# Graph attention: two of four chunks of a half weighted on ScalarE instead of one

## What was changed

`KV`, the number of chunks of a half that VectorE multiplies, goes from three to two. ScalarE multiplies the other two chunks, eight activations a half, and signals once after both. TensorE's wait for that signal moves from chunk 3 to chunk 2, since it is written as `k == KV`.

```diff
-    KV = HK - 1
+    KV = HK - 2
...
                             for h in range(2):
                                 act.wait_ge(w_ready, after(8 * t + 4 * h + 3))
-                                for n in range(H):
-                                    last = act.activation(msg[h][:, KV, n, 0:HD], rows[u][:, h * HK + KV, n * HD:(n + 1) * HD],
-                                                          ACT.Copy, scale=msg[h][:, KV, n, HD:])
+                                for k in range(KV, HK):
+                                    for n in range(H):
+                                        last = act.activation(msg[h][:, k, n, 0:HD], rows[u][:, h * HK + k, n * HD:(n + 1) * HD],
+                                                              ACT.Copy, scale=msg[h][:, k, n, HD:])
                                 last.then_inc(last_msg_ready, 1)
```

## The computation

```python
ft = (content @ W).reshape(N, H, D)            # N 6250, H 4, D 64
e = (s_src + p_src)[src] + (s_dst + p_dst)[dst]
e = leaky_relu(e, 0.2)
ex = exp(e - segment_max(e, dst)[dst])
a = ex / segment_sum(ex, dst)[dst]
msg = ft[src] * a[:, :, None]
out = segment_sum(msg, dst, num_segments=N)
```

## Baseline

| | |
|---|---|
| measured, median of three | 5696.82 us |
| profiled execution: time, span | 5681.31 us, 5679.5 us |
| TensorE, VectorE, ScalarE, GpSimd busy | 69%, 42%, 28%, 58% |
| L849, VectorE's weighting of three chunks | x488, mean 954 ns |
| L746, ScalarE's weighting, one head | x1952, mean 337 ns |
| L787, TensorE's sums | x3904, mean 462 ns |
| L567, GpSimd's gathers | x1568, mean 945 ns |

### Profiler output for the unedited kernel

How to read it: one execution, slowest core, us unless ns; L and a number is a source line. 1 busy time by engine, 2 the same in 40 slices (tenths; PEclk the granted TensorE clock), 3 DMA queues, 4 the chain that set the end, 5 groups by cost and what they waited for, 6 DMA issues and landing times. The chain is left out here.

```text
span 5679.5 us, 95932 instructions
## 1 busy us (share of the span) xinstructions
PE 3937.6 (69%) x17778; PEld 2580.0 (45%) x17779; DVE 2380.4 (42%) x6377; ACT 1587.4 (28%) x4088; POOL 3308.5 (58%) x3481
## 2 busy tenths in 40 slices
PE   3466676676766666422699557888888777876867
PEld 2345555555555555312466424444444444443434
DVE  3455556666666666644122522232232233322322
ACT  1133444444444444311232501111111111111112
POOL 0277777777666666233222167665666766676674
PEclk8688889889898988755899868999999999998998
DMA  2244444443333333111422575554445555565564
GB/s 78 67 107 108 108 107 108 107 107 103 97 95 92 92 91 85 39 39 39 123 90 89 195 206 159 136 139 128 129 133 148 149 141 138 145 162 145 149 160 107
DMA packets 430354, 659.37 MB, mean 116 GB/s; under 512 B 220062, under 2 KB 287757, under 8 KB 430183
## 3 DMA queue, kind: packets, MB, share of 16 engines
q0 software_dynamic: 195008, 576.06, 36.3%
q1 hardware_dynamic: 199662, 50.18, 4.2%
q10 hardware_dynamic: 35641, 32.63, 1.8%
HBM read 597.26 MB, written 62.19 MB: 116 GB/s over the span
## 5 line engine op out<-in xcount | busy, mean ns | idle before, releaser
L1775 POOL DMA_INDIRECT sums_and_experts_rows<-rows_sums,sums_and_experts_idx x1664 | 1595.2, 959 | 797.5 <-issue 493.0
L567 POOL DMA_INDIRECT attend_bounded_rows<-rows_attention,attend_bounded_idx x1568 | 1482.2, 945 | 837.0 <-issue 605.8
L787 PE MATMUL attend_bounded_accp<-attend_bounded_msg,attend_bounded_oh 128*128 128x260 f32 x3904 | 1159.1, 462 | 346.7 <-DVE attend_bounded_msg L849 344.0
L787 PEld LDWEIGHTS attend_bounded_accp<-attend_bounded_msg,attend_bounded_oh 128*128 128x128 f32 x3904 | 891.7, 234 | 538.6 <-issue 363.7
L1824 PE MATMUL sums_and_experts_accp<-sums_and_experts_rows,sums_and_experts_oh 128*128 x1658 | 622.9, 404 | 505.3 <-issue 214.1
L1963 ACT ACTIVATE sums_and_experts_hid<-sums_and_experts_up,all_aff 128x512 f32<-128x512 f32 (+1 forms) x416 | 311.0, 752 | 1121.5 <-PE sums_and_experts_up L1865 627.9
L746 ACT ACTIVATE attend_bounded_msg<-attend_bounded_rows,attend_bounded_msg 128x64 f32<-128x64 f32 x1952 | 519.3, 337 | 287.9 <-DVE attend_bounded_msg L846 278.2
L1824 PEld LDWEIGHTS sums_and_experts_accp<-sums_and_experts_rows,sums_and_experts_oh 128*128 x1658 | 164.2, 99 | 842.8 <-issue 785.3
L2062 DVE TENSOR_TENSOR sums_and_experts_oh<-sums_and_experts_nodes,all_dst_all 128x256 f32 x829 | 355.6, 429 | 360.8 <-issue 249.1
L1825 PE MATMUL sums_and_experts_accp<-sums_and_experts_rows,sums_and_experts_oh 128*128 x1658 | 474.7, 286 | 0.0
L849 DVE TENSOR_TENSOR attend_bounded_msg<-attend_bounded_rows,attend_bounded_weight 128x768 f32<-128x768 f32 x488 | 465.4, 954 | 16.9
(11 more groups left out here) (261 smaller groups left out, 3940.3 us busy)
## 6 DMA issues: line engine op xcount, KB each, us to landing
sums_and_experts_rows<-rows_sums,sums_and_experts_idx POOLq DMA_INDIRECT x1664, 3.1
attend_bounded_rows<-rows_attention,attend_bounded_idx POOLq DMA_INDIRECT x1568
experts_gelu_rows<-slot_rows SPq DMA_DIRECT2D x28, 516.0 KB, 3.8
src_runs<-src_units SPq DMA_DIRECT2D x829, 1.0 KB
collect_y<-results POOLq DMA_DIRECT2D x14, 896.0 KB, 7.1
rows_sums<-collect_thirds SPq DMA_DIRECT2D x7, 1344.0 KB, 5.1
sums_and_experts_own<-turned_rows ACTq DMA_DIRECT2D x53, 128.0 KB, 3.1
rows_attention<-project_rows SPq DMA_DIRECT2D x7, 910.0 KB, 4.3
```

The costliest lines, as they stand in the source:

```text
L567: pool.indirect_dma_start(rows[u][:, k, :], None, tab, bass.IndirectOffsetOnAxis(ap=idx[u][:, k:k + 1], axis=0)).then_inc(gathered[u][k * ...
L787: last = pe.matmul(accp[:, 0:H * A], oh[u % 2][h][:, k, :], msg[h][:, k, :, :].rearrange("p h a -> p (h a)"), start=(h == 0 and k == 0), s ...
L1775: pool.indirect_dma_start(rows[k][:, u, :], None, tab, bass.IndirectOffsetOnAxis(ap=idx[:, u, k:k + 1], axis=0)).then_inc(gathered[u], 16)
```

## Expected

The prediction took VectorE's superchunk-end wait for ScalarE's last weighting as closing the loop, competing early with GpSimd's gathers. Early 85 to 90 us plus late 160, less 15, made about +233 us: 5930 us, range 5850 to 5990.

## On the chip

The kernel now needs 3.0% more time.

With the change the kernel takes 5864.22 us (median of four, 5861.47 to 5867.94) against 5694.67 us for the kernel before, measured beside it: a ratio of 1.0298, 95% interval 1.0282 to 1.0315. That is 170 us slower. The profiled execution took 5862.65 us, 181 us more than the one before.

A forecast was written before the change was run, and what follows sets the result against it.

The forecast's parts named there:

- VectorE's shorter multiplications: VectorE's multiplication of a half gets some 0.3 us shorter; its earlier start meets the wait for ScalarE's last weighting.
- the superchunk's end: At each superchunk's end VectorE waits for ScalarE's last weighting before loading the next span; every end moves by 1.45 us.
- The rival: Register work overlaps ScalarE's tail, hiding its longer work; shorter VectorE multiplications speed the late stretch: 5650 us; chance of faster 0.03.
- the 2.27 us: Time from the tied end of ScalarE and VectorE to the next superchunk's start; the rival called it overlapping register work.
- 1.45 us a turn: At each superchunk's end, ScalarE finishes both halves near 1007.0 instead of 1005.57, 1.45 us later.
- change-over: Passage between ScalarE's two halves of a pair, included in the 4.1 us for both run back to back.
- Slack in the old loop: Early gather-paced stretch: 9 us of slack each 200 us eaten first; TensorE's slow stretches hide behind ScalarE: 15 us off.
- Second pairs of a superchunk: One-hots of a second pair wait for TensorE, itself waiting for ScalarE's last chunks: some 0.25 us more each.

## Afterwards

### Why the direction and the mechanism held, and the size was 60 us too large

**The main cause.** The change makes the kernel slower because VectorE, which opens each superchunk, first waits for ScalarE's last weighting at the turn from one superchunk to the next (195 turns), and ScalarE now ends 1.17 us later after its first weighting (3.93 us against 2.75 us) while VectorE is done 1.73 us ahead of it. With that one wait taken off VectorE's path (ScalarE tells GpSimd itself that the buffer is free), the changed kernel took 5669.19 us in place of 5864.22 us; the same edit on the kernel before gave 5700.42 us against 5696.97 us. So the whole loss hangs on that wait, and without it the moved chunks pay a little: 5669 against 5700 us, 0.5%.

**Where VectorE's saved time went.** The prediction said that VectorE's shorter multiplications would only meet the same wait. That held: each pair frees 0.54 us of VectorE (two times 954 less 686 ns), and its idle time before a superchunk's first instruction rose from 472 to 773 us.

**It is position, not amount.** The prediction put the cost at the superchunk's end. With the second chunk moved to ScalarE only in the first half of each pair the kernel took 5687.1 us, 10 us less than before; only in the second half, 5841.37 us, 144 us more. The activations are equally many in both. The first half's extra chunk costs something only beside the second's (5864 against 5841 us): the two join in one train of 3.93 us, where the second half's chunk alone makes ScalarE's span 3.71 us.

**The rival.** The prediction's strongest way to the other side was that the 2.27 us from ScalarE's end to the next superchunk overlap ScalarE's tail and hide its longer work. They do not: the next superchunk started 2.20 us after ScalarE's end, with the end 1.17 us later.

**The step that was mis-sized: 1.45 us a turn.** The prediction had ScalarE end 1.45 us later, and the 2.27 us from there to the next superchunk's first instruction unchanged. Its own terms, a start at 1002.83 and 4.1 us for both halves, end at 1006.93, 1.36 us after the old end at 1005.57; the rest is rounding upward. The traces give +1.17 us for ScalarE, since all 16 activations run in one train of 3.93 us with a start every 0.24 us and no gap between the halves, where a change-over had been added. And the time from ScalarE's end to the next superchunk shrank by 0.19 us (2.38 to 2.20 us): before, VectorE ended within 0.03 us of ScalarE, and now VectorE is long done. It was 2.20 us as well in both kernels with half of the change, where VectorE was done 0.5 and 1.2 us ahead. Together that is 0.99 us in place of 1.45 us, 90 us less over 195 turns. The Trainium skill, on the page "ScalarE: Activation LUTs", section "Rules for kernel authors", budgets about 0.3 us for an activation whose bias is read from SBUF, plus 0.83 ns an element; an estimate from it for 64 elements is 0.35 us. The trace has 0.334 us for one, while starts follow each other at 0.24 us.

**Slack in the old loop: about right.** The prediction let some 60 us be absorbed, 45 in the stretch where gathers were last and 15 where TensorE was. Measured, the time from the end of a new superchunk's one-hot rows to ScalarE's first copy of the transposed ones, where both waits show, shrank by 0.25 us a turn, 49 us. Of that 42 us lie in the first 92 turns (45 predicted) and 7 us in the others (15 predicted). In 37 of the 195 turns before, ScalarE's first copy came right behind its work on newly gathered rows, and in 58 others TensorE began its transposes more than 0.1 us after the one-hot rows were there; after, 22 and 9.

**Second pairs of a superchunk: too small.** The prediction had 0.25 us more for each, from TensorE's wait for ScalarE's chunks; measured were 0.66 us, 32 us over 48 of them in place of 9 to 12. These steps wait for the end of TensorE's sums, and these sums slowed down: in the 48 pairs ahead of them the granted clock averaged 0.70 during the sums, against 0.83 before. The wait that the prediction named is there: at the full clock the sums took 4.21 us in place of 3.74 us and began 0.27 us earlier after ScalarE's first weighting, so it is worth some 0.2 us (an estimate from these rows). With the chunk moved in the second half alone, no wait was added within the sums (3.74 us at the full clock) and the same steps still grew by 0.53 us, so most of the 0.66 us is the clock's.

The terms together: 283 us for the turns, less 60, plus 9, made the predicted 233; measured, 193 less 49 plus 32 make 176 us in the stage. The prediction's 5930 us was high by 66 us, inside its range of 5850 to 5990 us.

### What to carry to other kernels

Balance two engines by when each one's last instruction ends before the wait that opens the next round, not by their busy shares: ScalarE stood at 28% and still had no room, as both ended a pair within 0.03 us. Work moved to the slower engine was free early in the round and dear at its end (here 5687 against 5841 us). And before moving work, see whether the engine that opens the next round has to wait for the other at all; a buffer's release can go straight from each reader to the writer.

### What the runs showed of the hardware

ScalarE took 2.02 us for 8 activations of 128x64 and 3.93 us for 16, one start each 0.24 us. Eight activations, two chunks, more cost 1.9 us there, while a chunk more or less in VectorE's single instruction is 0.27 us (954 against 686 ns): a chunk is more than three times dearer on ScalarE. The page "VectorE: DVE Perf Modes" of the Trainium skill, section "The TRN2 errata", says that VectorE's and ScalarE's operations on SBUF take a fixed extra time for each instruction, which many small tiles pay one by one. VectorE's rows agree as far as they go: 256 columns more took 268 ns, so of the 686 ns for 512 columns some 150 ns do not depend on the size (an estimate from the two rows).

Not expected was TensorE's clock. With the longer loop the granted clock from 1200 to 2300 us was 0.83 of full speed against 0.90 before, as a mean over stretches at its two levels, 1.2 and 2.4 GHz; TensorE did the same matmuls, but fewer of them in a given time. It fell most, to 0.79, in the run where only the second half was moved, and was 0.89 again when VectorE's wait was taken off with ScalarE's work left as it was. The rows for 1200 to 2300 us (TensorE's busy time and matmuls, its weight loads, VectorE, ScalarE, GpSimd, the granted clock, DMA share, GB/s), for the kernel before, the one after, the one with the second half alone and the one with the wait taken off:

```profile
1200.00:2300.00 1100.00, 754.89 (x4227) 574.56 (x4224) 679.99 (x1852) 496.90 (x1615) 737.57 (x782) 0.90 0.35 94
```
```profile
1200.00:2300.00 1100.00, 773.04 (x3803) 550.96 (x3800) 547.88 (x1666) 655.00 (x2409) 671.68 (x712) 0.83 0.32 86
```
```profile
1200.00:2300.00 1100.00, 783.93 (x3844) 589.51 (x3844) 591.78 (x1684) 559.55 (x1956) 681.30 (x721) 0.79 0.32 87
```
```profile
1200.00:2300.00 1100.00, 789.86 (x4276) 568.64 (x4274) 622.64 (x1868) 743.94 (x2689) 749.70 (x794) 0.89 0.36 96
```

The 16 matmuls of a pair took 4.75, 5.32, 5.33 and 5.05 us in these kernels; where the clock was full throughout, 3.74, 4.21, 3.74 and 4.20 us. So in the second and the fourth a part is TensorE's own waits for ScalarE's chunks, while the third shows the clock alone. As the fourth differs from the second only in who waits for ScalarE before a buffer is free, VectorE's wait for ScalarE slowed TensorE as well. The Trainium skill ("TensorE: Matmul & The Clock Gate", Part 1) says that the clock follows how busy the array has been of late. These kernels agree in part: the two with some 3800 matmuls in the stretch had the lower clock, the two with over 4200 the higher, but of the two slow ones the one with more matmuls had the lower clock, which stays unexplained.
